# Attention beside a quantised feed-forward: gathers of two column tiles at once, low halves in place, diagonal blocks on GpSimd

## The chip, the cores and the metric
The kernel runs on one core of one Trainium2 chip. The metric is the device time of one execution in microseconds, as median of several runs. The chip's engines are TensorE (PE), VectorE (DVE), ScalarE (ACT), GpSimd (POOL) and SyncE (SP, which here only issues DMAs).

## The reference, cut to what matters
```python
xn = layernorm(x)                                  # x: 2 x 1024 x 1024, float32
q, k, v = xn @ wq, xn @ wk, xn @ wv                # 32 heads, 8 key/value heads, head size 32
q, k = rope(q), rope(k)
scores = q @ k.T / sqrt(32) + causal_mask          # 1024 x 1024 for each of 64 (batch, head)
s = (softmax(scores) @ v) @ wo
w_gu = sc_gu[g] * (nibble(qweight_gu) - (nibble(qzeros_gu)[g] + 1))   # 1024 x 5504, g = g_idx (a gather)
gate, up = xn @ w_gu                               # 2752 columns each
w_d = sc_d[g] * (nibble(qweight_down) - (nibble(qzeros_down)[g] + 1)) # 2752 x 1024
g = silu((silu(gate) * up) @ w_d)
out = x + s * g
```
The rows of scales and zeros are picked by an index that is an input, so the kernel gathers them.

## The kernel before
Every product is made from 16-bit halves: an operand is split into a high part and the rest (the low part), and high x high, high x low and low x high are summed. It has three stages. `project_qkv` normalises x and makes q, k, v. `attend_and_expand`, the one that the change touches, runs attention and the gate and up products side by side. `finish` projects the attention sums, makes the down product and joins both.

The second stage goes in **steps**. A step takes one head of attention (64 heads, steps 0 to 63) and one **unit** of the gate and up products: 128 columns of each (a column tile j, 22 of them, FTILES) for 512 of the 2048 tokens, so four units to a tile and 88 units. Steps 64 to 87 have a unit and no head. A step has eight slots i. Each engine has its own program for a step; the order in it is written out by hand, and engines meet by counting semaphores.

In slot i, TensorE (`step`, L1141) makes the scores of key tile t = ORDER[i] of the head, with ORDER = 7, 0, 6, 1, 5, 2, 4, 3: keys t x 128 and up, against queries from t x 128 to 1023, so 128 columns for tile 7 and 1024 for tile 0 (`scores`, L1061, in banks of at most 512 columns, two banks in turn; it waits until ScalarE has emptied the bank, L1073). Then come the maxima of a later head, the outputs of the head before (`outputs`, L1082) and six matmuls of the unit (`gate_up`, L1106; four slots for gate, four for up). The causal mask of the diagonal block is applied in two ways: for the first four tiles of ORDER (`ZEROED`) by GpSimd, for the other four by TensorE, which adds a block of -1e30 by a matmul with the identity (L1079).

ScalarE takes the exponentials of the scores as float32 into `probs` (L1188), whose two buffers alternate by head. The upper 16 bits of each float32 serve as a bf16 high half, `p_hi`, read with a stride of two elements. After the exponential of tile 5 ScalarE makes the Silu of the gate product (L1219), and after that of tile 2 it rounds a piece of rebuilt weights (L1164).

GpSimd (`gpsimd.low`, L1417) zeroes the diagonal block of a ZEROED tile by a select (L1425), waits for it, and subtracts: `p_lo = probs - p_hi`, float16, in a buffer of its own (L1430), tile by tile. `outputs` waits for it (L1092).

The weights of tile j + 1 are rebuilt during the four units of tile j, one **round** n = 0 to 3 each, plus two rounds for the down weights (`rounds_in`, L750). In a round VectorE subtracts and scales (`dve_rebuild`, L1313, L1319, L1322), ScalarE rounds to the high half (`act_high`, L1164, L1170), GpSimd makes the low half (`pool_low`, L1401, L1406) and at once gathers what tile j + 2's round n needs, two indirect DMAs (`gather_rows`, L139; rows of up to ROW = 320 words into `own`), or one for the down weights (`gather_down`, L147, ROW_D = 640 words). Position in GpSimd's step (L1438): low 0, low 1, down round of the step before, low 2 to 5, gate-and-up round, low 6, low 7.

SP's step issues the loads and stores; `prefetch` (L1011) starts the loads of wo from step 68 on, into memory of `room`, which also holds `probs`, `p_lo` and `o`.

Of the kernel before, what the change touches and what calls it, by code (L numbers as in the profile page):

```python
# [48 lines left out]
ROUNDS = KT // 2  # L49
PAIRS = 8  # L50
# [80 lines left out]
def slots_of(n):  # L131

    return [n // 2 * 4 + n % 2, n // 2 * 4 + 2 + n % 2]

# [635 lines left out]
def attend_and_expand(nc, ctx, small, last_high, drained, q_d, k_d, v_d, o_d, ident, maskb, qT, kT, qk_loaded, vn, v_loaded, probs, p_lo, o, o_stored,  # L770
                      qw_gu, qw_d, lanes, rows, xT, ht_d, wd_d, wo, w_in, w_loaded, w,
# [18 lines left out]
    ZEROED = ORDER[:ST // 2]  # L790
# [3 lines left out]
    with ExitStack() as mem:  # L794
        def sb(name, shape, dt):
            return mem.enter_context(nc.sbuf_tensor(name, shape, dt))
# [7 lines left out]
        p_hi = probs[:, :, :].bitcast(BF16).rearrange("p u (s c) -> p u s c", c=2)[:, :, :, 1]  # L804
        wg = sb("wg", [P, 2, 2, KT, 2 * P], F16)
# [137 lines left out]
        def sync(sp, tail):  # L943
# [67 lines left out]
            def prefetch(m, r):  # L1011

                if not isinstance(m, int) or R * m + r < HELD - 4:
                    return
                k = R * m + r - (HELD - 4)
                if k == 0:
                    for u in range(2):
                        sp.wait_ge(o_stored[u], 16 * (P // HD) * GROUPS // 2)
                if k < KT:
                    if k >= WO_STAGE:  # L1020
                        sp.wait_ge(wlo_done, k - WO_STAGE + 1)
                    load_wo(sp, wo, w_in, w_loaded, k)
                if k in (KT, KT + 1):
                    load_attended(sp, o_d, a, a_loaded, 0, 0, k - KT)
# [35 lines left out]
        def tensor(pe):  # L1060
            def scores(m, r, i):  # L1061
                if not exists(m, r):
                    return
                hd, u, q = head(m, r), r // REP, r % REP
                if i == 0 and r == 0 and isinstance(m, int) and m == 0:
                    pe.wait_ge(ones_set, 1)
                if i == 0 and r % 2 == 0:
                    pe.wait_ge(shift_loaded[r // 2 % 2], 64 * ((R // 4) * m + r // 4 + 1))
                for n, (t, c, e) in enumerate(SC):
                    if t != ORDER[i]:  # L1070
                        continue
                    if not isinstance(m, int) or NC * hd + n >= SC_BANKS:
                        pe.wait_ge(exp_done, NC * hd + n + 1 - SC_BANKS)  # L1073
                    bank = sc_ps[n % SC_BANKS]
                    added = c == t * P and t not in ZEROED
                    last = pe.matmul(bank[:, 0:e - c], kT[0:STACK + 1, u, t * P:(t + 1) * P],  # L1076
                                     qT[0:STACK + 1, u, q, c:e], start=True, stop=not added)
                    if added:
                        last = pe.matmul(bank[:, 0:P], maskb[:, BANK - P:BANK], ident[:, :], start=False, stop=True)  # L1079
                    last.then_inc(sc_ready, 1)  # L1080

            def outputs(m, r, i):  # L1082
# [9 lines left out]
                pe.wait_ge(lo_done, ST * hd + i + 1)  # L1092
# [208 lines left out]
        def dve_rebuild(dve, kind, n, j, u, number):  # L1301
            wt = tile_width(j)
            if kind == "g":
                dve.wait_ge(nibs_done, 2 * j + min(n + 1, 2))
                of_n = nibs[:, n % 2, :, 0:wt].bitcast(U8).rearrange("p h (f a b) -> p a b h f", a=2, b=2)[:, n // 2]
                held = own.rearrange("p (a b o) c -> p a b o c", b=2, o=2)[:, n // 2, :, n % 2, :]
# [3 lines left out]
                dve.wait_ge(gu_gathered[n], 32 * (j + 1))  # L1310
# [105 lines left out]
        def gpsimd(pool, tail):  # L1416
            def low(m, r, n):  # L1417
                if not exists(m, r):
                    return
                t = ORDER[n]  # L1420
                if t in ZEROED:
                    first = [k for k, c in enumerate(SC) if c[0] == t][0]
                    pool.wait_ge(exp_done, NC * head(m, r) + first + 1)
                    block = probs[:, r % 2, START[t] + t * P:START[t] + (t + 1) * P]
                    pool.affine_select(out=block, in_=block, pattern=[[1, P]], compare_op=ALU.is_ge, fill=0.0, base=0,  # L1425
                                       channel_multiplier=-1).then_inc(causal, 1)
                    pool.wait_ge(causal, len(ZEROED) * head(m, r) + n + 1)
                pool.wait_ge(exp_done, NC * head(m, r) + chunks_to(t))
                c = slice(START[t] + t * P, START[t] + S)
# [8 lines left out]
            def step(m, r):  # L1438
                low(m, r, 0)
                low(m, r, 1)  # L1440
                lows(*at(m, r, -1, R), 7)
                tail(pool, R * m + r, 1)
                low(m, r, 2)
                low(m, r, 3)
                tail(pool, R * m + r, 2)
                low(m, r, 4)
                low(m, r, 5)
                lows(m, r, 3)
                tail(pool, R * m + r, 3)
                low(m, r, 6)  # L1450
                low(m, r, 7)
# [703 lines left out]
def build(nc, x, wq, wk, wv, wo, qw_gu, qz_gu, sc_gu, gi_gu, qw_d, qz_d, sc_dn, gi_d, rope, lanes_in, out):  # L2155
# [12 lines left out]
    with ExitStack() as ctx:  # L2168
# [51 lines left out]
        p_lo = shape(room[:, held[1]:held[2]], F16, "p (u c) -> p u c", u=2)  # L2220
# [19 lines left out]
        def block_in(ap):  # L2240
# [16 lines left out]
                          nc, ctx, shifts, last_high, drained, q_d, k_d, v_d, o_d, ident, maskb, qT, kT, qk_loaded, vn, v_loaded, probs, p_lo, o,  # L2257
                          o_stored, qw_gu, qw_d, lanes, rows, xT, ht_d, wd_d, wo, wo_in,
# [78 lines left out]
```

## Time and profile before
| | |
|---|---|
| time, median of 3 runs | 2172.14 us (2172.05 to 2174.5) |
| profiled execution | 2170.03 us, its span 2168.3 us |
| busy: PE, DVE, ACT, POOL | 2139.3, 1523.9, 947.8, 1469.4 us |
| POOL L1430, low halves | x512, 618.8 us, mean 1225 ns |
| POOL L139, gathers for gate and up | x176, 177.6 us, mean 1009 ns |
| POOL L1425, selects | x256, 101.9 us, mean 398 ns |
| PE L1079, mask matmuls | x256, 56.3 us, mean 220 ns |

Attention runs from about 287 to 1355 us. An engine's busy time is the time in which at least one of its instructions ran. Matmuls overlap: a matmul's duration holds its way through the array, so what it costs the engine is the distance from its start to the next start, not its duration. In a row, "idle before" is the time for which the engine stood still ahead of these instructions, and what ended it.

### The profile page before, as it was taken

What the parts mean: (1) busy time and instruction counts of PE and PEld (TensorE: products, weight loads), DVE (VectorE), ACT (ScalarE), POOL (GpSimd) and SP (SyncE); (2) the same over time, 40 slices, a digit from 0 to 9 for tenths busy, and PEclk for the clock granted to TensorE, in tenths of its full rate; (3) what the DMA queues carried; (4) which work ended last, traced back from release to release, by engine and by line L of the source; (5) the groups of instructions that cost most, each with busy time, mean ns of one, the idle gap of its engine ahead of it and who ended that gap; (6) DMA issues with size and microseconds to landing.
All of it is one profiled execution on the core that took longest, in us unless ns stands there. A gap on an engine that the chain in (4) does not pass through costs nothing.

```text
span 2168.3 us, 38927 instructions
## 1 busy us (share of the span) xinstructions
PE 2139.3 (99%) x14848; PEld 1090.6 (50%) x14848; DVE 1523.9 (70%) x2544; ACT 947.8 (44%) x1646; POOL 1469.4 (68%) x1355
## 2 busy tenths in 40 slices
PE   7999999999999999999999999999999999999998
PEld 4555545555555555555555555444444444444443
DVE  5656768877788778877777873489868856565564
ACT  4433146666666666666666666233222221212111
POOL 4857699999999999999999999577600012323332
PEclk9999999999999999999999999999999999999999
DMA  6345223454455543555435544667569783333332
GB/s 208 107 101 128 59 64 84 92 95 89 98 104 103 100 83 90 113 103 99 74 97 105 110 74 93 136 186 217 144 203 323 248 294 113 111 112 111 112 122 87
DMA packets 295770, 270.58 MB, mean 125 GB/s; under 512 B 196540, under 2 KB 252342, under 8 KB 292512
## 3 DMA queue, kind: packets, MB, share of 16 engines
q1 hardware_dynamic: 283680, 225.81, 40.6%
q0 software_dynamic: 11904, 42.28, 7.5%
q8 instruction: 117, 1.92, 0.4%
q14 instruction: 69, 0.57, 0.1%
HBM read 177.09 MB, written 91.13 MB: 124 GB/s over the span
## 4 chain that ended last, share of the span: by engine, by line
PE 89%; DVE 4%; issue 3%; POOL 2%; DMA 2%; ACT 1%; SPq 0%; DVEq 0%; POOLq 0%; ACTq 0%
PE gu_ps L1136 33%; PE qk_ps L714 10%; PE out_ps L1779 10%; PE out_ps L1759 8%; PE sc_ps L1076 6%; PE mx_ps L1052 6%; PE dn_ps L1768 5%; PE dn_ps L1779 4%; PE o_ps L1099 4%; PE o_ps L1103 2%; PE v_ps L697 2%; DMA room<-down_scratch 1%; PE sc_ps L1079 1%; PE dn_ps L1771 1%; PE tr_ps L683 1%
## 5 line engine op out<-in xcount | busy, mean ns | idle before, releaser
L1136 PE MATMUL gu_ps<-xT,wg 128*128 128x512 f16 x4128 | 974.5, 378 | 3.4 <-DVE h L1351 3.4
L1430 POOL TENSOR_TENSOR room<-room 128x128 f16<-128x128 f32 (+7 forms) x512 | 618.8, 1225 | 26.9 <-ACT room L1188 4.6
L1136 PEld LDWEIGHTS gu_ps<-xT,wg 128*128 128x128 f16 x4128 | 368.6, 97 | 386.1 <-DVE h L1351 4.7
L1188 ACT ACTIVATE room<-sc_ps 128x512 f32<-128x512 f32 (+3 forms) x768 | 349.1, 489 | 399.3 <-PE sc_ps L1076 267.9
L2126 POOL TENSOR_TENSOR xT<-arena,xT 128x1024 f16<-128x1024 f32 x40 | 85.1, 2128 | 416.4 <-ACT xT L1894 416.4
L1076 PE MATMUL sc_ps<-arena 97*128 97x512 f16 (+3 forms) x768 | 217.8, 328 | 5.4 <-ACT room L1188 5.2
L1278 DVE TENSOR_REDUCE part<-mx_ps 128x1 f32<-128x512 f32 x256 | 164.4, 683 | 70.8 <-PE mx_ps L1052 70.8
L714 PE MATMUL qk_ps<-xT,w 128*128 128x512 f16 x960 | 212.5, 379 | 0.0
L139 POOL DMA_INDIRECT stock<-table_scratch,rows x176 | 177.6, 1009 | 40.0 <-issue 30.4
L1275 DVE CUSTOM_DVE_ANT_0 mx_ps<-mx_ps,maskb 128x128 f32<-128x128 f32 (+3 forms) x256 | 121.2, 514 | 101.4 <-PE mx_ps L1052 101.4
L1099 PE MATMUL o_ps<-arena,room 128*128 128x65 f16 x2240 | 191.2, 191 | 0.0
L1052 PE MATMUL mx_ps<-arena 96*128 96x512 f16 (+3 forms) x768 | 188.5, 325 | 0.6 <-DVE part L1278 0.5
L1103 PE MATMUL o_ps<-arena,room 128*128 128x33 f16 x2304 | 184.2, 178 | 0.0
L1099 PEld LDWEIGHTS o_ps<-arena,room 128*128 128x128 bf16 x2240 | 160.7, 97 | 23.6
L1103 PEld LDWEIGHTS o_ps<-arena,room 128*128 128x128 f16 x2304 | 148.7, 96 | 35.3
L1759 PE MATMUL out_ps<-room,arena 128*128 128x512 f16 x768 | 165.9, 379 | 0.0
L1275 DVE CUSTOM_DVE_ANT_0 mx_ps<-mx_ps,maskb,part 128x512 f32<-128x512 f32 (+3 forms) x256 | 131.7, 556 | 47.9 <-PE mx_ps L1052 47.6
L714 PEld LDWEIGHTS qk_ps<-xT,w 128*128 128x128 f16 x960 | 93.4, 98 | 108.0 <-issue 0.3
L1894 ACT ACTIVATE xT<-arena 128x1024 f16<-128x1024 f32 x40 | 42.3, 1057 | 226.5 <-DVE arena L2027 222.9
L1076 PEld LDWEIGHTS sc_ps<-arena 97*128 97x128 f16 x768 | 75.2, 98 | 101.9 <-ACT room L1188 32.7
L1759 PEld LDWEIGHTS out_ps<-room,arena 128*128 128x128 f16 x768 | 75.1, 98 | 90.6
L1401 POOL TENSOR_TENSOR wg<-wf,wg 128x512 f16<-128x512 f32 (+1 forms) x65 | 91.2, 1403 | 23.8 <-ACT wg L1164 23.7
(160 smaller groups left out, 3278.3 us busy)
## 6 DMA issues: line engine op xcount, KB each, us to landing
hidden_scratch<-hT SPq DMA_DIRECT2D x84, 256.0 KB, 3.2
o_scratch<-room SPq DMA_DIRECT2D x64, 260.0 KB, 9.5
room<-o_scratch SPq DMA_DIRECT2D x16, 1040.0 KB, 7.4
hT_in<-hidden_scratch SPq DMA_DIRECT2D x11, 1344.0 KB, 7.3
arena<-q_scratch SPq DMA_DIRECT2D x48, 256.0 KB
stock<-in_qw_d SPq DMA_DIRECT2D x42, 256.0 KB
down_scratch<-wd SPq DMA_DIRECT2D x42, 256.0 KB, 4.4
xin<-in_x SPq DMA_DIRECT2D x16, 512.0 KB, 4.3
```

What stands on the lines that cost most here:

```text
L139: pool.indirect_dma_start(own[:, i, 0:row_width(j)], None, tab_gu, bass.IndirectOffsetOnAxis(ap=rows[:, i:i + 1], axis=0), element_offset= ...
L714: last = pe.matmul(qk_ps[bank_of(e)][:, :], w[:, wp, s, j * P:(j + 1) * P], xT[:, xp, s, tc * BANK:(tc + 1) * BANK], start=(s == 0 and k = ...
L1052: pe.matmul(mx_ps[n % MX_BANKS][:, 0:end - first], qT[0:STACK, u, q + e, t * P:(t + 1) * P], kT[0:STACK, u, first:end], start=True, stop=T ...
L1076: last = pe.matmul(bank[:, 0:e - c], kT[0:STACK + 1, u, t * P:(t + 1) * P], qT[0:STACK + 1, u, q, c:e], start=True, stop=not added)
L1099: pe.matmul(o_ps[:, c:c + VW], hi, vn[:, u, k, :], start=first, stop=False)
L1103: last = pe.matmul(o_ps[:, c:c + VH], lo, vn[:, u, k, 0:VH], start=False, stop=final)
L1136: last = pe.matmul(to[:, :], wg[:, u, wp, s, cols], xT[:, xp, s, tokens], start=(s == 0 and k == 0), stop=(s == KT - 1 and k == 2))
L1188: act.activation(probs[:, r % 2, START[t] + c:START[t] + e], sc_ps[n % SC_BANKS][:, 0:e - c], ACT.Exp, scale=float(1.0 / np.sqrt(HD))).the ...
L1275: dve.tensor_tensor_reduce(found, found, maskb[:, BANK - width:BANK], -1.0, least, ALU.add, ALU.min, shift[:, p, e, t:t + 1]).then_inc(mx_ ...
L1430: pool.tensor_tensor(p_lo[:, r % 2, c], probs[:, r % 2, c], p_hi[:, r % 2, c], ALU.subtract).then_inc(lo_done, 1)
L1759: last = pe.matmul(out_ps[u][:, cols], aT[:, u, xp, s, :], w[:, wp, s, cols], start=(s == 0 and k == 0), stop=(s == KT - 1 and k == 2))
L1779: last = pe.matmul(to, stationary(hp, i), blocks[kind][:, wp, i, :], start=(first and i == 0 and k == 0), stop=(final and i == PAIRS - 1 a ...
```

## The change
Three things, all in the second stage.

**Low halves in place.** `p_lo` is no buffer any more, but the lower 16 bits of each float32 of `probs`, read and written as float16 with a stride of two elements. The 4608 words of `room` that the old buffer took are free; 2560 of them become `both`.

**Diagonal blocks.** GpSimd zeroes all eight, two adjacent tiles of ORDER in one select (over a pattern of 2 x 128 columns); TensorE adds no mask. One subtraction serves two tiles, 1152 columns in every pair (`LOW`). `lo_done` and `causal` count four a head in place of eight and four, and `outputs` of a tile wait for its pair. The order of GpSimd's step stays in units of pairs.

**Paired gathers.** For tiles 2 to 17 one gather brings the rows of two tiles (2 x ROW words a row), into `both` for n = 0, 1 and into `own` for n = 2, 3. They are issued in the rounds of odd tiles (1, 3, ... 15); even tiles' rounds issue none. In the rounds of tile 17, where the pairs end, the gathers for tile 18 are spread as 2, 0, 4, 2. There are 112 gathers in place of 176. SP waits for the last rebuild that reads `both` before it loads wo.

```diff
+FIRST_PAIRED, END_PAIRED = 2, 18
+def in_pair(j):
+    return FIRST_PAIRED <= j < END_PAIRED
+def gathers_to(j):
+    return sum(1 for i in range(j + 1) if not in_pair(i) or i % 2 == 0)
+def gather_pair(pool, tab_gu, own, both, rows, gu_gathered, j, n):
+    for b, i in enumerate(slots_of(n)):
+        if n < 2:
+            to = both[:, 2 * i * ROW:2 * (i + 1) * ROW]
+        else:
+            q = 2 * (n - 2) + b
+            to = own.rearrange("p s c -> p (s c)")[:, 2 * q * ROW:2 * (q + 1) * ROW]
+        pool.indirect_dma_start(to, None, tab_gu,
+                                bass.IndirectOffsetOnAxis(ap=rows[:, i:i + 1], axis=0), element_offset=j * ROW
+                                ).then_inc(gu_gathered[n], 16)
...
-    ZEROED = ORDER[:ST // 2]
+    LOW = [ORDER[n:n + 2] for n in range(0, ST, 2)]
+        p_lo = probs[:, :, :].bitcast(F16).rearrange("p u (s c) -> p u s c", c=2)[:, :, :, 0]
...
                 if k == 0:
                     for u in range(2):
                         sp.wait_ge(o_stored[u], 16 * (P // HD) * GROUPS // 2)
+                    sp.wait_ge(wf_done, round_number(END_PAIRED - 2, "g", ROUNDS - 1) + 1)
...
-                    added = c == t * P and t not in ZEROED
                     last = pe.matmul(bank[:, 0:e - c], kT[0:STACK + 1, u, t * P:(t + 1) * P],
-                                     qT[0:STACK + 1, u, q, c:e], start=True, stop=not added)
-                    if added:
-                        last = pe.matmul(bank[:, 0:P], maskb[:, BANK - P:BANK], ident[:, :], start=False, stop=True)
+                                     qT[0:STACK + 1, u, q, c:e], start=True, stop=True)
...
-                pe.wait_ge(lo_done, ST * hd + i + 1)
+                n = [k in tiles for tiles in LOW].index(True)
+                pe.wait_ge(lo_done, len(LOW) * hd + n + 1)
...
-                dve.wait_ge(gu_gathered[n], 32 * (j + 1))
+                dve.wait_ge(gu_gathered[n], 32 * gathers_to(j))
...
-                if j + 1 < FTILES:
+                if in_pair(j + 1):
+                    if j % 2:
+                        gather_pair(pool, tab_gu, own, both, rows, gu_gathered, j + 1, n)
+                elif j + 1 == END_PAIRED:
+                    for k in {0: [0], 1: [], 2: [1, 2], 3: [3]}[n]:
+                        gather_rows(pool, tab_gu, own, rows, gu_gathered, j + 1, k)
+                elif j + 1 < FTILES:
                     gather_rows(pool, tab_gu, own, rows, gu_gathered, j + 1, n)
...
+                tiles = LOW[n]
+                first, second = [START[t] + t * P for t in tiles]
+                pool.wait_ge(exp_done, NC * head(m, r) + chunks_to(tiles[0]) + 1)
+                blocks = probs[:, r % 2, first:first + 2 * (second - first)].rearrange("p (a c) -> p a c", a=2)[:, :, 0:P]
+                pool.affine_select(out=blocks, in_=blocks, pattern=[[0, 2], [1, P]], compare_op=ALU.is_ge, fill=0.0, base=0,
+                                   channel_multiplier=-1).then_inc(causal, 1)
+                pool.wait_ge(causal, len(LOW) * head(m, r) + n + 1)
+                pool.wait_ge(exp_done, NC * head(m, r) + chunks_to(tiles[-1]))
+                c = slice(START[tiles[0]] + tiles[0] * P, START[tiles[-1]] + S)
                 pool.tensor_tensor(p_lo[:, r % 2, c], probs[:, r % 2, c], p_hi[:, r % 2, c], ALU.subtract
                                    ).then_inc(lo_done, 1)
...
             def step(m, r):
                 low(m, r, 0)
-                low(m, r, 1)
                 lows(*at(m, r, -1, R), 7)
                 tail(pool, R * m + r, 1)
+                low(m, r, 1)
+                tail(pool, R * m + r, 2)
                 low(m, r, 2)
-                low(m, r, 3)
-                tail(pool, R * m + r, 2)
-                low(m, r, 4)
-                low(m, r, 5)
                 lows(m, r, 3)
                 tail(pool, R * m + r, 3)
-                low(m, r, 6)
-                low(m, r, 7)
+                low(m, r, 3)
                 tail(pool, R * m + r, 4)
```

## Rows read from the trace of the kernel before

**Rows 1.** The page: busy times; the chain that ended last, by engine.
```profile
PE 2139.3 (99%) x14848; PEld 1090.6 (50%) x14848; DVE 1523.9 (70%) x2544; ACT 947.8 (44%) x1646; POOL 1469.4 (68%) x1355
...
PE 89%; DVE 4%; issue 3%; POOL 2%; DMA 2%; ACT 1%; SPq 0%; DVEq 0%; POOLq 0%; ACTq 0%
```

**Rows 2.** 350 to 1300 us: window (columns as rows 3), then groups of GpSimd's instructions.
```profile
350.00:1300.00 950.00, 949.17 (x8480) 513.56 (x8477) 747.41 (x1509) 587.12 (x1110) 897.57 (x910) 1.00 0.48 97
...
L1430 POOL TENSOR_TENSOR room<-room 128x256 f16<-128x256 f32 x456 | 552.6, 1229 | 22.0 <-ACT room L1188 2.2
L139 POOL DMA_INDIRECT stock<-table_scratch,rows x114 | 113.0, 991 | 25.9 <-issue 20.3 <-ACT room L1188 0.2
...
L1430 POOL TENSOR_TENSOR room<-room 128x640 f16<-128x640 f32 x57 | 71.8, 1260 | 0.0
...
L1430 POOL TENSOR_TENSOR room<-room 128x512 f16<-128x512 f32 x57 | 60.0, 1053 | 0.9
```

**Rows 3.** Window of one step: length; PE, PEld, DVE, ACT, POOL busy; clock; DMA.
```profile
806.40:823.10 16.70, 16.70 (x152) 9.00 (x151) 14.80 (x28) 10.59 (x20) 15.88 (x17) 1.00 0.82 123
```

**Rows 4.** Timeline of TensorE within a step: start, duration, instructions.
```profile
816.87 0.38 PE L1076 MATMUL sc_ps<-arena 97*128 97x512 f16 x1
817.08 0.60 PE L1052 MATMUL mx_ps<-arena 96*128 96x512 f16 x2
...
819.21 0.39 PE L1076 MATMUL sc_ps<-arena 97*128 97x512 f16 x1
819.44 0.22 PE L1079 MATMUL sc_ps<-ident,maskb 128*128 128x128 f16 x1
819.50 0.28 PE L1052 MATMUL mx_ps<-arena 96*128 96x128 f16 x2
```

**Rows 5.** Waits of TensorE's weight loads, 300 to 1350 us: total, times, longest.
```profile
PEld sc_ps L1076 <- ACT room L1188: 28.4, 59, 1.3
```

**Rows 6.** Timeline of ScalarE in the same step.
```profile
815.05 0.49 ACT L1188 ACTIVATE room<-sc_ps 128x384 f32<-128x384 f32 x1 [1.15 <-PE sc_ps L1079]
...
818.77 0.87 ACT L1188 ACTIVATE room<-sc_ps 128x256 f32<-128x256 f32 x2
```

**Rows 7.** Lines of GpSimd: duration ns min/median/max (L147, L438, L430).
```profile
L147 POOL DMA_INDIRECT stock<-table_down_scratch,rows x44: 902/1232/1767, 210.7 to 1586.3; - x44
...
L438 POOL TENSOR_TENSOR ql<-rot,qh x40: 1149/1156/1611, 49.6 to 293.8; 128x512 f16<-128x512 f32 x40
...
L430 POOL TENSOR_TENSOR swap<-swap,cs x40: 1261/1270/3328, 38.5 to 290.1; 128x512 f32<-128x512 f32 x40
```

**Rows 8.** Timeline of TensorE, outputs: high and low halves in turn.
```profile
817.52 0.20 PE L1099 MATMUL o_ps<-arena,room 128*128 128x65 f16 x1
817.55 0.18 PE L1103 MATMUL o_ps<-arena,room 128*128 128x33 f16 x1
817.58 0.19 PE L1099 MATMUL o_ps<-arena,room 128*128 128x65 f16 x1
```

**Rows 9.** Timelines of GpSimd and VectorE near 812 us, and of TensorE at 825.
```profile
811.97 1.89 POOL L1430 TENSOR_TENSOR room<-room 128x1024 f16<-128x1024 f32 x1
...
812.10 2.31 DVE L1313 TENSOR_TENSOR wf<-stock 128x512 f32<-128x512 uint8 x1
...
825.59 0.19 PE L1099 MATMUL o_ps<-arena,room 128*128 128x65 f16 x1
```

**Rows 10.** Timelines at the last head: GpSimd, then TensorE.
```profile
1360.65 2.26 POOL L1430 TENSOR_TENSOR room<-room 128x512 f16<-128x512 f32 x2
...
1364.46 0.19 PE L1099 MATMUL o_ps<-arena,room 128*128 128x65 f16 x1
```

**Rows 11.** Timeline of VectorE after attention.
```profile
1378.72 0.68 DVE L1313 TENSOR_TENSOR wf<-stock 128x512 f32<-128x512 uint8 x1
...
1397.57 0.69 DVE L1319 TENSOR_TENSOR stock<-stock 128x512 f32<-128x512 uint32 x1 [6.08 <-DMA stock<-table_down_scratch,rows]
...
1398.90 0.68 DVE L1351 SCALAR_TENSOR_TENSOR h<-gu_ps,h 128x512 f32<-128x512 f32 x1
```

More of the change, by code:

```diff
@@ L767, with attend_and_expand @@
 ALL_ROUNDS = round_number(FTILES - 1, "d", 1) + 1
-def attend_and_expand(nc, ctx, small, last_high, drained, q_d, k_d, v_d, o_d, ident, maskb, qT, kT, qk_loaded, vn, v_loaded, probs, p_lo, o, o_stored,
-                      qw_gu, qw_d, lanes, rows, xT, ht_d, wd_d, wo, w_in, w_loaded, w,
+def attend_and_expand(nc, ctx, small, last_high, drained, q_d, k_d, v_d, o_d, maskb, qT, kT, qk_loaded, vn, v_loaded, probs, o, o_stored,
+                      qw_gu, qw_d, lanes, rows, both, xT, ht_d, wd_d, wo, w_in, w_loaded, w,
                       whi_done, wlo_done, a, a_loaded, qwg, qwd, own, own_d, tab_gu, tab_d, dn_loaded, nibs, dif,
@@ L1305, in dve_rebuild @@
                 of_n = nibs[:, n % 2, :, 0:wt].bitcast(U8).rearrange("p h (f a b) -> p a b h f", a=2, b=2)[:, n // 2]
-                held = own.rearrange("p (a b o) c -> p a b o c", b=2, o=2)[:, n // 2, :, n % 2, :]
+                if in_pair(j) and n < 2:
+                    held = both.rearrange("p (b o t c) -> p b o t c", b=2, o=2, t=2)[:, :, n % 2, j % 2, :]
+                elif in_pair(j):
+                    held = own.rearrange("p (q t) c -> p q t c", t=2)[:, 2 * (n - 2):2 * (n - 1), j % 2, :]
+                else:
+                    held = own.rearrange("p (a b o) c -> p a b o c", b=2, o=2)[:, n // 2, :, n % 2, :]
                 scale = held[:, :, 0:2 * wt].bitcast(F32)
@@ L1419, in low @@
                     return
[L1420 to L1429, printed above, removed]
+                tiles = LOW[n]
[7 more added lines that the diff above has]
+                c = slice(START[tiles[0]] + tiles[0] * P, START[tiles[-1]] + S)
                 pool.tensor_tensor(p_lo[:, r % 2, c], probs[:, r % 2, c], p_hi[:, r % 2, c], ALU.subtract
@@ L2219, in build @@
         probs = shape(room[:, held[0]:held[1]], F32, "p (u c) -> p u c", u=2)
-        p_lo = shape(room[:, held[1]:held[2]], F16, "p (u c) -> p u c", u=2)
+        both = room[:, held[1]:held[1] + KT // 2 * 2 * ROW].bitcast(U32)
         o = shape(room[:, held[2]:held[3]], F32, "p (u t c) -> p u t c", u=2, t=ST)
@@ L2256, in build @@
         ahead, second, units_done, units_stored, tiles_stored = attend_and_expand(
-                          nc, ctx, shifts, last_high, drained, q_d, k_d, v_d, o_d, ident, maskb, qT, kT, qk_loaded, vn, v_loaded, probs, p_lo, o,
-                          o_stored, qw_gu, qw_d, lanes, rows, xT, ht_d, wd_d, wo, wo_in,
+                          nc, ctx, shifts, last_high, drained, q_d, k_d, v_d, o_d, maskb, qT, kT, qk_loaded, vn, v_loaded, probs, o,
+                          o_stored, qw_gu, qw_d, lanes, rows, both, xT, ht_d, wd_d, wo, wo_in,
                           w_loaded, w, whi_done, wlo_done, a, a_loaded, qwg, qwd, own, own_d, tab_gu, tab_d,
```

## The prediction

> **What bounds the kernel now.** I read the profile's page first. TensorE is busy 99% of the span and makes up 89% of the chain that ended last [rows 1]. The reader is to see two things there: nothing but TensorE can be worth much, and GpSimd's 68% is an average over stages. The change touches that stretch alone. So I read it next: from 350 to 1300 us lie 57 steps (114 gathers at two a step), 950 / 57 = 16.67 us each [rows 2]. There TensorE is busy for 949.2 of the 950 us at a granted clock of 1.00, GpSimd for 897.6, VectorE for 747.4 (13.1 us a step) and ScalarE for 587.1. The window of a single step shows the same: GpSimd 15.88 of 16.70 us, VectorE 14.80, ScalarE 10.59 [rows 3]. The average over the kernel had hidden a second engine that is nearly full.
>
> Is TensorE really the pacemaker there, or is it only shown as busy? The timeline of one step says that it is: matmul follows matmul at the pace of its columns, 0.22 us for 512 columns [rows 4]. One place is an exception. GpSimd is a close second: 15.75 us a step, and of the 0.92 us left 25.9 / 57 = 0.45 us lie before gathers (mostly "issue"), and ScalarE is waited for in 2.4 us of the whole 950 [rows 2]. GpSimd therefore has some 16.6 us to do in a step of 16.67. It keeps up, and no more. This decides what may be added to it.
>
> **Removed: the mask matmuls (-16.0 us of TensorE).** Four a head, 64 heads, 256 in all. Each takes 0.06 us from its start to the next matmul's (819.44 to 819.50), all four of a step alike [rows 4]. The score matmul of 512 columns ahead of a mask takes 0.23 us (819.21 to 819.44), the one followed by no mask 0.21 (816.87 to 817.08): 0.01 more goes. That is 0.25 us a step, 64 x 0.25 = 16.0 us. The 0.22 us that the profile gives as duration of a mask matmul is no price: its tail lies under the next one. The Trainium skill (TensorE: Matmul & The Clock Gate, Back-to-back issue gap) has a sustained 81 ns for a 128-column matmul in a stream of weight loads and matmuls; by that the 256 would give 20.7 us. This trace's 0.06 us speaks against it, and the sum goes by the trace.
>
> **What is late next (+3.8 us).** The exception is the score matmul of tile 4 (819.21). It waits for a bank that ScalarE empties: weight loads of scores stood still for ScalarE 59 times from 300 to 1350 us, once a step, 28.4 us together [rows 5]. ScalarE comes late since it has a run without a gap behind the exponential of tile 5: 0.49 us for it, a table load, the Silu, a second table load, and from 818.77 the first exponential of tile 2, which is done when the score matmul starts at 819.21 [rows 4, 6]. The run begins when the scores of tile 5 are complete (815.05, released by the mask matmul L1079). Between tile 5's scores and tile 4's, TensorE loses two masks (tiles 5 and 2), 0.12 us; ScalarE's run starts only one mask, 0.06 us, earlier. The wait thus grows by 0.06 us in each step, 64 x 0.06 = 3.8 us. A step becomes 16.67 - 0.25 + 0.06 = 16.48 us, and the net is 16.0 - 3.8 = 12.2 us.
>
> **Moved to GpSimd, and taken from it.** Per step, from the groups of 350 to 1300 us [rows 2]:
> - Subtractions: 456 / 57 = eight, mean 1.229, together 9.83 us. The two forms that are steady (512 columns 1.053, 640 columns 1.260) give 1.617 ns a column and 0.225 us a start; eight starts and 4608 columns by that are 9.25, so 0.58 us are waits for VectorE. Four merged ones of 1152 columns: 4 x (0.225 + 1.863) = 8.35, with the same 0.58 8.93 us: -0.90.
> - Selects: four stay four, each over 2 x 128 columns. No row has one of 256. Bounds: nothing for the extra 128 columns, or the subtractions' 1.617 ns for each: 0 to +0.21, 0 to +0.83 for four. A select has one operand where a subtraction has two, yet its columns are not free: I take 0.6.
> - Gathers: attention's 64 steps rebuild tiles 1 to 16; of those the odd ones gather pairs, two a step, and the even ones gather nothing. One fewer a step on average: 0.991 and its 0.227 of idle time, -1.22. A paired gather moves rows of 2560 bytes. The gather of the down projection moves such rows now, in 0.902 to 1.232 us (shortest and median) against a mean of 0.991 [rows 2, 7]: -0.09 to +0.24, I take +0.1.
> - The low halves are written with a stride of 4 bytes instead of packed. No row has such a write. Bound below: nothing, since the bf16 operand of these subtractions is read at this stride already, and they are quicker (1.053) than the same width with a packed f16 operand (median 1.156, L438 [rows 7]). Bound above: 1.270 us, what 512 columns cost with all operands and the output f32 (L430 [rows 7]), 20%, that is +1.67 us a step. The stride of the read operand is the nearest row, so I take 0.
> Sum: 16.6 - 0.90 + 0.6 - 1.22 + 0.1 = 15.2 us a step against 16.48. In the 32 steps that do gather it is 16.5, in the others 13.9, in turns of four steps, so GpSimd falls back by a tenth at most and stays hidden behind TensorE.
>
> **Edits at nothing, with their cover.** (a) TensorE loads the strided low halves as weights. The high halves have this stride already, and hi and lo alternate at 0.03 us [rows 8], so a strided load hides behind a 33-column matmul; behind the 65-column one it must too. (b) The outputs of a tile wait for its pair. GpSimd finishes tiles 7 and 0 at 811.97 + 1.89 = 813.86, and their first use is at 825.59 [rows 9]: 12 us of cover. It is shortest for the last head: tiles 4 and 3 end at 1362.91 and tile 4 is used at 1364.46 [rows 10]: 1.5 us, more when GpSimd lags less. (c) The first select waits for the second tile's first chunk. GpSimd lags behind there anyway: it takes up tile 0 at 811.97 [rows 9] in a step that begins at 806.4 [rows 3]. Only its own queue stands behind it. (d) SP gets a wait ahead of the loads of wo. Queued behind it are the loads and stores of its later steps; in the same step it has already waited for the low half of the hidden unit, which VectorE makes after the awaited rebuild. Nothing. (e) At the end of pairing four gathers fall in one step. They delay the gather of the down projection by 2.5 us; VectorE already sat idle for it 6.08 us until 1397.57, and behind this wait stand the rest of the rebuild and the product of h (1398.90) [rows 11]. That product would end at about 1402.1; TensorE wants its bank 5.2 us after the product's operand was complete (the 24 matmuls of the other product at some 0.22), near 1404. It is hidden; if landings take longer, up to 2 us.
>
> **The rivals.**
> 1. No give-back (0.10): ScalarE's run starts earlier by more than I say, or the wait lay elsewhere. Gain 16.0 us: 2156.1.
> 2. Seams and VectorE eat most of it (0.10 for a gain of 4.3 to 10, and 0.08 for a change within 0.2%). GpSimd's reads hold up VectorE's two-operand work: the rebuild at 812.10 took 2.31 us beside a GpSimd subtraction that ran from 811.97 for 1.89, and 0.68 us at 1378.72 after attention [rows 9, 11]. Merged, every subtraction is 2.1 us long, with no gap in its middle in which VectorE gets in. Five such operations in a step with two rebuilds, each 0.5 us later, take VectorE from 14.8 [rows 3] to 17.3 us; on the mean of 13.1 [rows 2] that is at most 15.6, under 16.48, so only the depth of the queues decides. At 0.15 us lost in each of 32 steps the gain is 7.4 (2164.7), at 0.3 it is 2.6 (2169.5). The Trainium skill (SBUF — State Buffer, Who interferes with whom) says that of a GpSimd instruction reading SBUF and a VectorE one with two SBUF inputs the later to issue is blocked until the other ends; by that rule, the trace agrees at 812.10.
> 3. Slower (0.13): GpSimd becomes the pacemaker through the strided write. It is so from 16.48 - 15.2 = 1.28 us a step, 15% on the 8.35 us of subtractions, and slower than before from 16.67 - 15.2 = 1.47 us, 18%. At the upper bound of 20% a step is 16.87: +0.2 x 64 = 13 us, 2185; with the selects at their dear end (+0.23 x 64 more) 2200. Against it: the stride is one that the reads of the same instruction have.
> 4. The masks go, and the lag of GpSimd had cost something unseen (0.03): 2150 to 2155.
>
> **How the numbers follow.** The profiled execution is 2170.03 us (span 2168.3 and 1.7 around it), 2.1 below the median of 2172.14; the saving is a difference and holds for both: 2157.8 for a profiled execution, 2172.1 - 12.2 = 2159.9 as median. Forecast with 0.56 (gain 10 to 14: 2158 to 2162). The range takes in rival 1 and the weak forms of rival 2, and leaves out rival 3 and the case of no difference: 2154.5 to 2167. About 0.2% (4.3 us) is what a measurement can tell from no change: faster 0.79, same 0.08, slower 0.13.
>
> **What would show it.** No L1079 any more; 57 steps in 939 us; matmul work otherwise at the same pace. The idle time of score weight loads released by ScalarE grows from 28.4 to about 32 us. GpSimd: 256 subtractions of about 2.2 us, selects of 0.4 to 0.6, 112 gathers, busy some 14 us a step with idle time that waits for ScalarE. I am wrong if merged subtractions pass 2.5 us, if outputs' weight loads wait for GpSimd, or if hi and lo no longer alternate at 0.03 us.

## The result, and the profile after

| | before | after |
|---|---|---|
| median | 2173.53 us (20 runs) | 2177.38 us (20 runs) |
| profiled execution, its span | 2170.03, 2168.3 us | 2178.82, 2177.1 us |
| first score matmul to last (attention) | 1065.9 us | 1069.5 us |
| last score matmul to last unit matmul | 235.2 us | 240.0 us |
| after that | 579.6 us | 579.6 us |

The ratio is 1.0018, 95% interval [1.0012, 1.0025]: 3.9 us slower, and just inside the 0.2% within which I had put "no change". I had forecast 12.2 us faster. The three stretches are read off TensorE's timeline. Attention took 3.6 us more in place of 12 less; the next stretch differs by more in the profiled pair (+4.8) than the medians leave room for. The clock is most of it: behind a stall of TensorE of 3.75 us that ends at 1443 the granted clock was 0.72 from 1440 to 1445 us and 0.60 from 1445 to 1450, up to (0.28 + 0.40) x 5 = 3.4 us lost, where the kernel before had 1.00 from 1430 to 1445.

The page of the kernel after, against [rows 1]:
```profile
PE 2130.9 (98%) x14592; PEld 1076.2 (49%) x14592; DVE 1566.5 (72%) x2544; ACT 948.7 (44%) x1646; POOL 1370.7 (63%) x1035
...
PE 80%; DVE 6%; issue 4%; ACT 4%; POOL 3%; DMA 2%; SPq 0%; DVEq 0%; ACTq 0%; POOLq 0%
```
TensorE is busy for 8.4 us less and GpSimd for 98.7 us less, yet VectorE is busy 42.6 us longer with the same 2544 instructions, and holds 6% of the chain where it held 4.

Window and groups of GpSimd from 350 to 1300 us, after, against [rows 2]:
```profile
350.00:1300.00 950.00, 935.80 (x8227) 498.61 (x8226) 774.42 (x1505) 587.34 (x1109) 807.68 (x627) 1.00 0.50 97
...
L1464 POOL TENSOR_TENSOR room<-room 128x1152 f16<-128x1152 f32 x227 | 491.0, 2163 | 23.1 <-ACT room L1212 8.6
L1459 POOL TENSOR_SCALAR_AFFINE_SELECT room<-room 128x256 f32<-128x256 f32 x227 | 112.2, 494 | 101.7 <-ACT room L1212 101.0
...
L155 POOL DMA_INDIRECT stock<-table_scratch,rows x30 | 32.6, 1088 | 6.8 <-issue 5.2 <-ACT room L1212 0.2
L155 POOL DMA_INDIRECT room<-table_scratch,rows x28 | 26.7, 953 | 6.3 <-issue 4.3
```
GpSimd did what the prediction said: 807.68 / (227 / 4) = 14.2 us a step, subtractions of 2.163, selects of 0.494, and 101 us in which it waits for ScalarE. TensorE now stands still for 14.2 of the 950 us, where it stood still for 0.8.

Waits from 300 to 1350 us, after: total, times, longest. Before, the four on maxima read 3.1, 3.2, nothing and 0.5 us, in this order.
```profile
POOL room L1459 <- ACT room L1212: 112.4, 69, 3.0
...
PEld sc_ps L1101 <- ACT room L1212: 29.4, 55, 1.3
...
PEld mx_ps L1078 <- DVE part L1302: 11.2, 14, 1.3
PEld mx_ps L1078 <- DVE shift L1299: 11.1, 8, 1.4
...
PE mx_ps L1078 <- DVE shift L1299: 7.1, 8, 0.9
PE mx_ps L1078 <- DVE part L1302: 6.5, 8, 0.9
```
The new waits are for VectorE, which has to reduce the maxima of a later head before TensorE may write their bank again. In the distances between maxima matmuls there are 16 stalls of about 1.02 us, 16.3 us together; before, five with 1.4 us together. They come in pairs, in one tile of two (at 359 and 368 us, 493 and 502, 627 and 636): the tiles whose rounds gather.

One of them, in the timelines of GpSimd, VectorE and TensorE, after:
```profile
754.12 2.11 POOL L1464 TENSOR_TENSOR room<-room 128x1152 f16<-128x1152 f32 x1
...
756.85 2.11 POOL L1464 TENSOR_TENSOR room<-room 128x1152 f16<-128x1152 f32 x1
...
754.29 2.21 DVE L1322 TENSOR_SCALAR stock<-stock,lanes 128x512 uint32<-128x512 uint32 x1
...
757.11 2.40 DVE L1348 TENSOR_TENSOR stock<-stock 128x512 f32<-128x512 uint32 x1
759.54 1.53 DVE L1351 SCALAR_TENSOR_TENSOR stock<-stock 128x512 f32<-128x512 f32 x1
760.99 1.27 DVE L1302 TENSOR_REDUCE part<-mx_ps 128x1 f32<-128x512 f32 x2
...
761.73 0.34 PE L1078 MATMUL mx_ps<-arena 96*128 96x384 f16 x1 [0.76 <-DVE part L1302]
```
L1322 starts 0.17 us after a subtraction and takes 2.21 us in place of 0.47; L1348 starts 0.26 us after the next one and takes 2.40 in place of 0.68. They end 0.27 and 0.55 us after the end of the subtraction that they started beside. L1351 follows (1.53 us in place of 0.69, beside GpSimd's low half of the weights, L1430), and the reduction that TensorE waits for stands behind all three in VectorE's order. From 300 to 1350 us the median of L1348 is 1.883 us, where the same operation before (L1319) had 1.114. Not every operation is worse off: another one of VectorE's, a tensor-scalar that takes 0.28 us alone, was held longer before the change (median 2.705 us) than after it (L1317, median 1.576), and TensorE stood still ahead of maxima for only 1.4 us in all of attention then:
```profile
L1293 DVE TENSOR_SCALAR stock<-stock x31: 282/2705/3064, 309.1 to 1311.4; 128x256 uint32<-128x256 uint32 x31
```

### The profile page after: what moved, and what is told of

Same layout as the page of the kernel before. It is cut to its first block, busy times and chain, and to the rows that moved or that the text cites. A ratio compares the mean times of both kernels' runs of the same rounds, so it can differ in the third digit from the quotient of the medians.

```text
span 2177.1 us, 38095 instructions
## 1 busy us (share of the span) xinstructions
PE 2130.9 (98%) x14592; PEld 1076.2 (49%) x14592; DVE 1566.5 (72%) x2544; ACT 948.7 (44%) x1646; POOL 1370.7 (63%) x1035
## 4 chain that ended last, share of the span: by engine, by line
PE 80%; DVE 6%; issue 4%; ACT 4%; POOL 3%; DMA 2%; SPq 0%; DVEq 0%; ACTq 0%; POOLq 0%
PE gu_ps L1160 28%; PE qk_ps L738 10%; PE out_ps L1809 10%; PE out_ps L1789 8%; PE sc_ps L1101 5%; PE dn_ps L1798 5%; PE mx_ps L1078 4%; PE dn_ps L1809 4%; PE o_ps L1123 3%; PE v_ps L721 2%; ACT L1212 2%; ACT L1243 1%; PE o_ps L1127 1%; DVE mx_ps L1299 1%; DMA room<-down_scratch 1%
## 5 line engine op out<-in xcount | busy, mean ns | idle before, releaser
L1464 POOL TENSOR_TENSOR room<-room 128x1152 f16<-128x1152 f32 x256 | 555.1, 2168 | 26.0 <-ACT room L1212 9.6
L1101 PE MATMUL sc_ps<-arena 97*128 97x512 f16 (+3 forms) x768 | 210.3, 328 | 6.9 <-ACT room L1212 5.5
L1078 PE MATMUL mx_ps<-arena 96*128 96x512 f16 (+3 forms) x768 | 190.7, 325 | 13.7 <-DVE shift L1299 7.1
L1459 POOL TENSOR_SCALAR_AFFINE_SELECT room<-room 128x256 f32<-128x256 f32 x256 | 127.6, 498 | 113.6 <-ACT room L1212 112.8
L1078 PEld LDWEIGHTS mx_ps<-arena 96*128 96x128 f16 x768 | 72.7, 98 | 81.1 <-DVE part L1302 11.2
```

What stands on the lines that cost most here:

```text
L1078: pe.matmul(mx_ps[n % MX_BANKS][:, 0:end - first], qT[0:STACK, u, q + e, t * P:(t + 1) * P], kT[0:STACK, u, first:end], start=True, stop=T ...
L1464: pool.tensor_tensor(p_lo[:, r % 2, c], probs[:, r % 2, c], p_hi[:, r % 2, c], ALU.subtract).then_inc(lo_done, 1)
```

## The experiments

Two theories to begin with. **Hold:** a merged subtraction holds VectorE's operations off for its whole 2.1 us, and that ate the masks' gain. **Something else:** the masks were worth little, the strided halves cost, or the seam at the end of pairing did it. "Maxima" is the sum of TensorE's stalls between maxima matmuls.

| run | median us | ratio, interval | attention us | maxima us |
|---|---|---|---|---|
| before, after | 2173.5, 2177.4 | 1.0018 [1.0012, 1.0025] | 1065.9, 1069.5 | 1.4, 16.3 |
| b_nomask | 2171.85 | 0.9994 [0.9985, 1.0003] | 1063.5 | 13.5 |
| a_split | 2164.74 | 0.9960 [0.9947, 0.9974] | 1055.8 | 2.5 |
| a_seam | 2176.66 | 1.0013 [1.0004, 1.0022] | 1069.6 | 16.5 |
| a_unpaired | 2194.08 | 1.0091 [1.0076, 1.0107] | 1086.3 | 36.1 |
| a_half | 2165.39 | 0.9968 [0.9956, 0.9980] | 1055.8 | 2.5 |
| a_wide | 2179.22 | 1.0031 [1.0019, 1.0043] | 1070.6 | 17.1 |
| a_split_mask | 2175.20 | 1.0009 [1.0000, 1.0018] | 1066.8 | 0.4 |
| a_split_wo | 2168.54 | 0.9975 [0.9966, 0.9985] | 1057.1 | 2.1 |
| a_split_unpaired | 2205.81 | 1.0148 [1.0133, 1.0164] | 1099.8 | 31.4 |
| b_inplace | 2172.48 | 0.9996 [0.9986, 1.0005] | 1066.4 | 0.3 |
| a_mask | 2185.08 | 1.0055 [1.0040, 1.0070] | 1078.2 | 13.2 |

Ratios are to the kernel before, timed again beside each run (medians 2173.0 to 2173.5 us). A second profile of that kernel has 1065.5 us of attention and 0.9 us of maxima stalls. Attention in one profile holds a chance part: in some of them the granted clock falls near 295 us for 1.7 us' worth of work (after, a_seam, a_split_mask, a_split_wo, a_split_unpaired, b_inplace, a_mask), in the others it stays at 1.00 there.

**a_split: the merge alone undone.** Selects, signals, pairing and in-place halves stay. (One thing comes with it: the first piece no longer waits for the second tile's exponentials. The next run takes that away again.)
```diff
-                pool.wait_ge(exp_done, NC * head(m, r) + chunks_to(tiles[-1]))
-                c = slice(START[tiles[0]] + tiles[0] * P, START[tiles[-1]] + S)
-                pool.tensor_tensor(p_lo[:, r % 2, c], ...).then_inc(lo_done, 1)
+                for t in tiles:
+                    if t == tiles[-1]:
+                        pool.wait_ge(exp_done, NC * head(m, r) + chunks_to(t))
+                    c = slice(START[t] + t * P, START[t] + S)
+                    last = pool.tensor_tensor(p_lo[:, r % 2, c], ...)
+                last.then_inc(lo_done, 1)
```


> The kernel after, with each tile subtracted by itself again (eight subtractions a head; selects still two blocks at once, low halves in place, gathers paired). Theory of the hold-up: a merged subtraction of 2.11 us keeps VectorE out for its whole length, so VectorE's maxima come late and TensorE stands still 16 times for about 1 us; with subtractions of 0.4 to 1.9 us these stalls go, and the time is about 14 us less than after, 2163. Rival: what VectorE loses is the sum of GpSimd's reading time, whatever its pieces; GpSimd then has 0.9 us more to do in a step, and the time is that of after or up to 5 us more, 2177 to 2182.

Window from 350 to 1300 us, TensorE's waits on maxima from 300 to 1350, then one place in the timelines of GpSimd and VectorE, of a_split:
```profile
350.00:1300.00 950.00, 946.50 (x8315) 504.27 (x8314) 707.23 (x1524) 593.13 (x1122) 872.60 (x864) 1.00 0.52 99
...
PE mx_ps L1078 <- DVE part L1302: 1.6, 6, 0.3
```
```profile
757.32 2.70 POOL L1466 TENSOR_TENSOR room<-room 128x512 f16<-128x512 f32 x2
...
757.56 1.34 DVE L1342 TENSOR_TENSOR wf<-stock,room 128x512 f32<-128x512 uint8 x1
```
12.6 us faster than the changed kernel, and 8.3 faster than before. GpSimd is busier by 65 us in the window, and TensorE waits less. VectorE's L1342 got in after the first of two subtractions and took 1.34 us; beside a merged one it took 2.35. Attention is 13.7 us shorter, of which 1.7 is the clock near 295 us (granted 0.66 from 295 to 300 in the changed kernel, 1.00 here); the maxima's stalls are 13.8 us shorter, which more than covers the other 12.0.

**a_half: two pieces of 576 columns**, a split in time that is none by tiles.
```diff
+                start, end = START[tiles[0]] + tiles[0] * P, START[tiles[-1]] + S
+                for c in (slice(start, (start + end) // 2), slice((start + end) // 2, end)):
...
```


> The kernel after, with each pair's 1152 columns subtracted in two equal pieces of 576 (longest 1.16 us in place of 2.11; eight a head as in a_split, whose longest is 1.9). Theory of the hold-up: what counts is the length of one subtraction, since VectorE's rebuild can get in between two. Then no maxima stall is left (a_split had six of 0.42 us, after sixteen of 1.03) and the time is that of a_split (2164.7) or up to 3 us less. Rival: a_split gained by starting its first piece earlier than the second tile's last exponential, not by shorter pieces; here no piece starts earlier, and the time is that of after, 2177.

Its subtractions, and TensorE's waits on maxima:
```profile
L1465 POOL TENSOR_TENSOR room<-room 128x576 f16<-128x576 f32 x460 | 573.2, 1268 | 22.1 <-ACT room L1212 5.8
...
PE mx_ps L1078 <- DVE part L1302: 1.9, 4, 0.5
```
The same time as a_split; four stalls are left, not none as expected. So it is the length of the instruction, and neither which tile it serves nor an earlier start.

**a_wide: one subtraction for two pairs**, 2304 columns, 4.07 us.
```diff
-                pe.wait_ge(lo_done, len(LOW) * hd + n + 1)
+                pe.wait_ge(lo_done, len(LOW) // 2 * hd + n // 2 + 1)
...
+                if n % 2 == 0:
+                    return
...
-                c = slice(START[tiles[0]] + tiles[0] * P, START[tiles[-1]] + S)
+                c = slice(START[LOW[n - 1][0]] + LOW[n - 1][0] * P, START[tiles[-1]] + S)
```


> The kernel after, with one subtraction for two pairs (2304 columns, 0.225 + 2304 x 1.617 ns = 3.95 us), two a head, outputs waiting for four tiles at once. Theory of the hold-up: VectorE's operations with two operands wait up to 3.95 us; each of the sixteen stalls of 1.03 us grows by up to 1.9 and others join: 30 us and more above after, over 2205. Rival (GpSimd's total work decides): it has 0.45 us less to do in a step than after, and the time is that of after or less.

GpSimd, VectorE and TensorE at one of its long stalls:
```profile
750.85 4.03 POOL L1466 TENSOR_TENSOR room<-room 128x2304 f16<-128x2304 f32 x1
...
751.44 3.98 DVE L1389 TENSOR_TENSOR hT<-h,hT 128x512 f16<-128x512 f32 x1
...
756.21 0.23 PE L1078 MATMUL mx_ps<-arena 96*128 96x128 f16 x1 [1.60 <-DVE shift L1299]
```
The mechanism is there, a 3.98 us hold of an operation that takes 0.68, but only 1.8 us are lost over the changed kernel. Half as many instructions catch fewer operations: VectorE is busy 708.3 us in the window, less than the 774.4 of the changed kernel, and TensorE loses as much. The size forecast for this run missed: the loss does not grow with the length alone.

**a_split_mask: a_split with the four mask matmuls a head back.**
```diff
+                    added = c == t * P and t in ORDER[ST // 2:]
...
+                    if added:
+                        last = pe.matmul(bank[:, 0:P], maskb[:, BANK - P:BANK], ident[:, :], start=False, stop=True)
```


> a_split with the four mask matmuls of tiles 5, 2, 4 and 3 back on TensorE (GpSimd still zeroes all blocks, so its work is that of a_split). It prices the 256 mask matmuls in a kernel whose GpSimd is not full. By the prediction's sum: 12 us above a_split, 2177. Rival: the masks lie partly in waits, as in b_nomask where their removal brought 1 us: 2165 to 2170.

Score weight loads waiting for ScalarE, 300 to 1350 us, of a_split_mask and then of a_split:
```profile
PEld sc_ps L1102 <- ACT room L1215: 30.0, 63, 1.3
```
```profile
PEld sc_ps L1101 <- ACT room L1212: 35.2, 64, 1.3
```
With GpSimd's instructions short, the masks are worth 10.5 us of the time and 11.0 of attention (9.3 without the clock near 295 us, which fell in a_split_mask and not in a_split). The stalls ahead of tile 4's scores grow from 0.17 to 0.23 us and from 0.06 to 0.12: 0.06 in each step, as forecast. Against the gain stand 2.1 us more at the maxima.

**a_mask: the changed kernel with the masks back**, the same edit without the split.

> The changed kernel with the 256 mask matmuls of before put back on TensorE (the selects stay as well, so they only cost). With per-tile subtractions the same edit cost 10.5 us. Theory (VectorE's delays are what bounds the changed kernel, and a slower TensorE gives them cover): the masks cost only part of that here, the stalls of the maxima shrink from 16 us to some 8, and the time is 2179 to 2183. Rival (the merged subtractions cost a fixed sum each, wherever TensorE stands): the prices add, 2177.4 + 10.5 = 2188 us.

7.7 us, between the two theories. Maxima stalls shrink only to 13.2 us. So in the changed kernel the masks' removal did gain. A slower TensorE gives VectorE a little cover, and not as much as I expected: the stalls were to shrink to some 8 us.

**b_nomask: the kernel before without any mask matmul** (the masks of four diagonal blocks are left out), no merge, nothing in place.
```diff
-                    added = c == t * P and t not in ZEROED
+                    added = False
```


> The kernel before, without its 256 mask matmuls and nothing in their place: the causal mask of the diagonal blocks of tiles 5, 2, 4 and 3 is left out. It prices the removal by itself. By my sum (0.25 us a step less on TensorE, 0.06 given back at ScalarE's run) it takes 12 us less than the kernel before, ratio 0.9944. Rival: GpSimd, with some 16.6 us of work in a step, becomes the pacemaker of a step of 16.48, and no more than (16.67 - 16.6) x 64 = 4 us are gained, ratio 0.998; subtractions would then never wait for ScalarE, and weight loads of the outputs or exponentials would wait for GpSimd.

Window from 350 to 1300 us, then waits from 300 to 1350, of b_nomask:
```profile
350.00:1300.00 950.00, 938.14 (x8251) 500.82 (x8249) 733.86 (x1510) 589.96 (x1113) 899.70 (x910) 1.00 0.52 97
```
```profile
DVE stock L1319 <- DMA stock<-table_down_scratch,rows: 16.6, 14, 1.4
PE mx_ps L1052 <- DVE shift L1275: 11.0, 14, 0.9
...
POOL room L1430 <- ACT room L1188: 1.8, 2, 1.3
```
TensorE's 16 us are gone and the time moves by 0.06%, which its interval can't tell from nothing. GpSimd hardly waits for ScalarE (1.8 us), its gather of the down rows comes late, VectorE waits for that once a tile (16.6 us; 0.7 before), and TensorE for VectorE. That fits a GpSimd with no room for a step that is 0.25 us shorter. Its relief was needed, since the same masks are worth 10.5 us where it has it; only its form was wrong.

**a_unpaired: the changed kernel with 176 gathers again; a_split_unpaired: the same of a_split.**
```diff
-FIRST_PAIRED, END_PAIRED = 2, 18
+FIRST_PAIRED, END_PAIRED = 2, 2
...
```
SP's extra wait and the spread gathers of tile 18 go with it.

> The kernel after, with the gathers of before (two a round, no pairs, and none bunched at the end). GpSimd has 1.2 us more to do in a step, 16.0 in place of 14.8, and every step alike. If the length of a merged subtraction alone causes the stalls of the maxima, they stay or grow more frequent: 2173 to 2180 (the seam's 4.7 us are saved in any case). If they come from GpSimd's place against VectorE, which swings in turns of eight steps with the paired gathers, they are gone or in every step: gone gives 2158 to 2161, in every fourth step about as now.

> The changed kernel with per-tile subtractions and with unpaired gathers, 176 in place of 112. Theory (GpSimd's room): unpaired gathers put some 1.1 us a step back on GpSimd, which then needs about 16.4 us of a 16.5 us step; the gather for the down rows comes late, VectorE waits for it as it did in b_nomask (2171.85 us), with four more selected blocks a head: 2172 to 2178. Rival (the pairing is needed only with merged subtractions, since it is VectorE that is full there): GpSimd's lag stays hidden, 2165 to 2167.

In a_unpaired every tile has the pair of stalls that every second one had, and a third of 0.35 us: 36.1 us against 16.3, 16.7 us of time. More stalls were one of the two outcomes expected, but 2194 us is 14 above its range. So these stalls take two things, a long subtraction and a tile in whose rounds GpSimd gathers. For a_split_unpaired both numbers were far too low: pairing is worth 41 us there. VectorE and TensorE, then windows of 5 us (the clock is the third column from the right), of a_split_unpaired:
```profile
427.71 0.69 DVE L1347 TENSOR_TENSOR stock<-stock 128x512 f32<-128x512 uint32 x1 [7.03 <-DMA stock<-table_down_scratch,rows]
...
429.79 0.34 PE L1077 MATMUL mx_ps<-arena 96*128 96x384 f16 x1 [4.33 <-DVE part L1301]
```
```profile
425.00:430.00 5.00, 0.67 (x6) 0.21 (x5) 2.25 (x4) 1.71 (x3) 4.55 (x5) 1.00 0.91 227
430.00:435.00 5.00, 5.00 (x39) 2.57 (x38) 4.10 (x12) 0.90 (x2) 4.83 (x6) 0.66 0.17 51
```
GpSimd is nearly full: it waits for ScalarE 17.5 us in 1050, against 42.4 in a_split. The down gather is issued at 419.59, 1.9 us ahead of six loads of the next heads (from 421.52 on), its rows are used at 427.71, and the DMA engines are 0.91 to 0.95 busy. In a_split the same gather goes out at 412.32, 7.0 us ahead of the first of those loads (419.32), and its rows are used at 417.95. That GpSimd's lack of room is what brings the gather up to the loads is my reading; no run moves the gather alone. Seven such stalls of 3.6 to 4.5 us make 27.8 us. The granted clock falls behind each, to between 0.50 and 0.83 as means over 5 us of its two levels, 2.4 and 1.2 GHz. The shortfalls over attention add up to 18.8 us, 1.7 of them near 295 us; some fall into the stalls themselves and cost nothing. Attention is 44.0 us longer than in a_split, 28.9 of them stalls, and the 15.1 that are left are of that size.

**b_inplace: the kernel before with the low halves in place, alone.**
```diff
+        p_lo = probs[:, :, :].bitcast(F16).rearrange("p u (s c) -> p u s c", c=2)[:, :, :, 0]
```


> The kernel before with one edit: the low halves go into the lower 16 bits of the exponentials. Theory (a strided 16-bit write costs GpSimd nothing, a strided weight load TensorE nothing): within 0.1% of before, subtractions at a mean of 1.22 to 1.25 us, high and low outputs still 0.03 us apart. Rival (the strided write costs up to 20% of a subtraction): means of 1.4 us and more, and since GpSimd has 0.1 us a step to spare in the kernel before, 2180 us and more.

GpSimd's 512-column form in b_inplace, against 1053 in [rows 2]:
```profile
L1431 POOL TENSOR_TENSOR room<-room 128x512 f16<-128x512 f32 x57 | 60.2, 1056 | 0.9
```
The strided write costs nothing, and neither do strided weight loads.

**a_seam: the four gathers of one step spread as 2, 2, 2, 2.**
```diff
-                    for k in {0: [0], 1: [], 2: [1, 2], 3: [3]}[n]:
+                    for k in {0: [0], 1: [2], 2: [1], 3: [3]}[n]:
```


> The kernel after, with the gathers for tile 18 issued 2, 2, 2, 2 in the four rounds of tile 17 in place of 2, 0, 4, 2 (the first pair of slots of n = 2 is free since tile 16). Theory of the seam: the four gathers delay the down gather by 2.5 us, VectorE is held 8.0 us by it, the sums of weights that start soon after are late, and the stall of 3.75 us at 1439 with the low clock behind it follows: the time is 4.7 to 8 us less than after, 2169 to 2173, and the stall at 1439 is gone. Rival: that stall is VectorE's low half of wo (3.61 us where 1.2 is usual) caught between GpSimd's subtractions by chance, and the time stays at 2177.

VectorE and TensorE behind the seam, of a_seam:
```profile
1404.16 0.69 DVE L1348 TENSOR_TENSOR stock<-stock 128x512 f32<-128x512 uint32 x1 [8.42 <-DMA stock<-table_down_scratch,rows]
...
1441.85 51.98 PE L1160 MATMUL gu_ps<-xT,wg 128*128 128x512 f16 x240 [2.54 <-DVE h L1380]
```
The seam is not it, and the stall near 1440 is still there. In the changed kernel the rows come at 1404.82, 8.01 us late for VectorE, and TensorE does not stall there. Here the down gather is issued 2.4 us earlier (1393.60 against 1396.01) and its rows come 0.66 us earlier. The medians differ by 0.7 us, and the intervals of the two ratios overlap.

**a_split_wo: a_split with VectorE's low half of wo behind the product of h.** The largest stall left in a_split is near 1428 us; the changed kernel has the same one:
```profile
1439.03 3.61 DVE L1398 SCALAR_TENSOR_TENSOR room<-room 128x1024 f16<-128x1024 f32 x1
1442.57 0.68 DVE L1380 SCALAR_TENSOR_TENSOR h<-gu_ps,h 128x512 f32<-128x512 f32 x1
...
1443.30 96.23 PE L1160 MATMUL gu_ps<-xT,wg 128*128 128x512 f16 x432 [3.75 <-DVE h L1380]
```
```diff
                     if i == 0:
                         gated(*at(m, r, -1, R))
+                        wo_low(*at(m, r, -1, R))
...
-                wo_low(m, r)
```


> The changed kernel with per-tile subtractions (as in the run a_split, 2164.74 us), and with VectorE's low half of wo (L1398) one place later in its order: behind the product of h (L1380) instead of ahead of it. Theory: the stall of 3.5 us that TensorE has near 1428 us in a_split (released by VectorE's h) is nothing but that low half, 3.61 us long beside GpSimd's sums, standing ahead of h. It goes, and with it up to 3.5 us: 2161 to 2162 us. Rival: h is late by GpSimd's and ScalarE's sums as well, the stall moves to the next step or grows at 1483 and 1525 us, and the time stays at 2164 to 2165.

The rival is nearer, and neither number came. That stall goes, others come (2.00 us at 1436 for GpSimd's low half of weights; 3.19 at 1529 for h, which was 1.22 in a_split), and the time is 3.8 us longer than a_split. The kernel before has the same 3.62 us operation at 1430.45 with h right behind it, and TensorE does not stall there. Why it stalls in one and not in the other stays open.

## Why the prediction was wrong

**The step that failed is the cover that I gave to VectorE's delay, rival 2: the forecast's sum has it at nothing.** I had seen the mechanism and its row [rows 9], and named the merged subtraction with no gap in its middle. Then I set it against a sum: five operations, each 0.5 us later, at most 15.6 us a step against 16.48. VectorE did stay under that, 774.42 / 56.75 = 13.6 us a step, and TensorE still lost 16.3 us, 1.0 us in each of 16 places. A sum over a step cannot show it: what counts is how late one reduction of the maxima is against the one matmul that needs its bank. I priced this at 0.15 to 0.3 us for each of 32 gathering steps and gave it no case worse than "no change"; it was 16.3 / 32 = 0.5. With the forecast's own terms: -12.2 + (16.3 - 1.4) = +2.7. The medians say +3.9. The profiled attention says +3.6, of which 0.34 x 5 = 1.7 is a lower clock at its start (last section), so +1.9.

**"Moved to GpSimd" was right as a sum and wrong as an account.** 15.2 us of need a step against 14.2 busy and the gaps beside them, selects 0.49 where I took 0.55 (0.398 and 0.15), subtractions 2.16 against 2.09 and 0.15 of waits. But merging was booked only as GpSimd's saving of 0.90 us. a_split returns that saving (872.60 us of the window, 15.2 a step of about 16.5), GpSimd still hides, and the time falls by 12.6 us. The saving bought nothing.

**Masks and give-back were right:** 12.2 forecast; in a_split against a_split_mask attention shows 11.0, less 1.7 for the clock near 295 us, plus the 2.1 that the maxima took back, 11.4, with 0.06 us a step given back as said. By the Trainium skill's 81 ns for a 128-column matmul (TensorE: Matmul & The Clock Gate, Back-to-back issue gap) the masks would have been worth 20.7 us, an estimate from that page, and the agreement would be worse. **Strided halves at nothing were right** (b_inplace), **and so was the seam** (a_seam): 8.01 us of idle time in place of 6.08, hidden. **Rival 3 did not happen,** but what it feared stands close by: with a GpSimd that has little or no room left, the masks' gain is gone (b_nomask) or 41 us are lost (a_split_unpaired).

My profiled execution of before, 2170.03 us, lies at the low end of the 20 runs (2170.08 to 2175.32). I had corrected for 2.1 us of that; it is 3.5. Four of the 20 lie at 2170.1 to 2170.7 and the others at 2172.1 and above. A second profiled execution took 2171.05 us with the clock at 1.00 near 295 us as well, so it did not catch the upper group, and what sets the groups apart stays open.

The best version is a_split, 2164.74 us: everything of the change but the merged subtraction.

## What to carry to other kernels

Where GpSimd and VectorE both work from SBUF beside a full TensorE, the length of one GpSimd instruction is a cost to VectorE, and the sum of GpSimd's time doesn't show it: merge what is issued (selects, gathers), and keep element-wise instructions short. Here pieces of 576 columns (mean 1.27 us) and pieces of one tile (0.4 to 1.9 us) did equally well, and one of 1152 columns (2.16 us) cost 12.6 us. The length alone does not give the size of the loss: 4.07 us cost only 1.8 more (a_wide), and in tiles whose rounds issue no gather the 2.16 us brought no stall. Before booking a merge as a saving, look in VectorE's timeline for the short result that TensorE waits for, and ask which long operations can now stand ahead of it. And when work is taken from the pacemaker, first see which engine is next: here GpSimd had 0.1 us a step to spare, and taking the masks away alone gave nothing.

## What the hardware showed that I had not expected

- VectorE's operations with one tensor from SBUF are held as well: L1322 took 2.21 us in place of 0.47 and L1317 2.06 in place of 0.28 beside subtractions of 2.11. The product of h, with one operand from PSUM, is not: 0.672 to 0.692 us over 63 of them in the same kernel, 29 of which began beside a GpSimd element-wise operation with 0.5 us or more still to go. The Trainium skill (SBUF — State Buffer, Who interferes with whom) lists the tensor-scalar form among those that can take the shared port pair, and says that the second to issue blocks until the first is done; these rows agree, as L1322 ends 0.27 us after its subtraction and L1317 0.15 us.
- A hold can outlast one instruction. In the kernel before, L1293 (0.28 us alone) began at 776.54 beside the issue of a gather and ended at 779.60, 0.16 us after the second of two subtractions that ran from 777.18 to 779.44: it got in neither behind the gather nor between the two. A gap between short pieces is no promise that VectorE gets in.
- A stall costs more than itself, and not always. Behind TensorE's wait for ScalarE near 294 us (2.47 us of idle time in each kernel) the granted clock from 295 to 300 us was 0.66 after the change and 1.00 before. Behind the seven stalls of 3.6 to 4.5 us in a_split_unpaired it fell each time; behind one of 3.53 us near 1428 us in a_split it stayed at 1.00.
- Doubling the length of every hold once more cost hardly anything (a_wide: 17.1 us of stalls against 16.3), with half as many instructions that can hold one.
